# Four heads' scores at once in four PSUM banks, and one ring of three banks for everything else

### What does this kernel compute?

```python
def block(x):                                   # (4, 512, 256)
    x = x + ln(attention(ln(x)))
    return x + ln(ffn(ln(x)))                   # ln: layer norm over 256 features

def attention(x):                               # 4 heads of 64 features each
    q, k, v = heads(x @ Wq + bq), heads(x @ Wk + bk), heads(x @ Wv + bv)
    w = softmax(einsum('bdsh,bdth->bdst', q, k) / 2)
    return merge(einsum('bdst,bdth->bdsh', w, v)) @ Wo + bo

def ffn(x):                                     # N = 2048 tokens
    xf = ln(x) * gamma + beta
    cluster = argmax(sign(xf) @ cluster_sigs.T)
    tile = argmax(where(in_cluster, sign(xf) @ tile_sigs.T, -inf))
    x_slice = xf[token, 4 features of its tile]
    mn, mx = min and max of x_slice over all tokens that chose the same tile
    u = clip((x_slice - mn) / (mx - mn + 1e-8), 0, 1 - 1e-6)
    gi = clip(int(u * 16), 0, 15)
    delta = (bases[tile, j, gi] + slopes[tile, j, gi] * (u - gi / 16) * 16) * scale[tile]
    return x + scatter(delta)
```

### What was edited?

Scores now have four banks. In the slot that opens a tile PE computes the scores of all its four heads, then the four weighted sums of the tile before; the four turns to transposed weights follow in that slot and the three after it, each with the fills of its slot. DVE takes the four row maxima in the opening slot, ACT three of the four exps there and one in the next. The first tile has a layout of its own. Transposed weights and fills share one ring of three banks, used strictly in the order of PE's work. Beside it:

- DVE copies out 12 of the 64 turned matrices where it copied 20; ACT copies the others.
- The projections multiply the high part of the input with both parts of the weights before they need its low part.
- The statistics of a sequence's input are handed over by halves, each with its own call of the inverse root on POOL, and each half is normalized by itself.
- The loads: only the identity is loaded through ACT's queue, the q and k biases and the other constants go through SyncE's, and V's weights come behind the biases. The ACT split of V's weights is moved from ahead of the work into a slot.
- Warm-up transposes at the start: 20 where there were 30, and none where there were 12 before the first projection.
- The mask of not chosen tiles ("far") is made by ACT, before it copies the turned one-hot matrix, and no longer by DVE; the running extremes are updated with one addition and one minimum for both tiles and both extremes, where each tile and extreme had an instruction.
- One matmul for the tie breaks of both tiles; all the slot numbers of POSTS, PREPS and X_STEPS are new (not shown).

```diff
-WARM_UP = 30
-WARM_BETWEEN = 12
...
-TURN = 4
-WEIGH = 6
-NS, NT2, NX = 3, 2, 2
+NS, NR = 4, 3
...
-RECIP = 2
-START = {"low_q": -13, "low_k": -13, "low_v": -9, "low_o": 6, "biases": -13, "table": 0, "route_signs": -1,
-         "slope_signs": -1, "route": 1, "high_o": 3}
+RECIP = 0
+HEADS, SPREAD, LAST_SPREAD = 2, 2, 4
+START = {"low_q": -14, "low_k": -14, "low_v": -8, "low_o": 6, "high_v": -9, "biases": -13, "table": -1,
+         "route_signs": -8, "slope_signs": -6, "route": -6, "high_o": -3}
+UNIT = {"score": (0, 0, 0, 0), "max": (0, 0, 0, 0), "exp": (0, 0, 0, 1),
+        "turn": (0, 1, 2, 3), "weigh": (4, 4, 4, 4)}
+FIRST_UNIT = {"score": (0, 0, 2, 2), "max": (0, 0, 2, 2), "exp": (2, 2, 2, 3),
+              "turn": (2, 2, 2, 3), "weigh": (5, 5, 5, 5)}
+WARM_UP = 20
+WARM_BETWEEN = 0
+
+
+def slot_of(stage, g):
+
+    return g - g % H + (FIRST_UNIT if g < H else UNIT)[stage][g % H]
+
+
+def slots_of(stage):
+
+    at = {}
+    for g in range(NU):
+        at.setdefault(slot_of(stage, g), []).append(g)
+    return at
+
+
+UNITS = {stage: slots_of(stage) for stage in UNIT}
+
+
+def units_at(stage, s):
+    return UNITS[stage].get(s, [])
+
+
+def heads_slot(n):
+    return slot_of("weigh", H * n + H - 1) + HEADS
 
...
+def all_uses():
+
+    uses = []
+    for s in SLOTS:
+        uses += [("turn", g) for g in units_at("turn", s)] + fills_at(s)
+    return uses
+
+
+USES = all_uses()
+ORDER = {use: at for at, use in enumerate(USES)}
+
+
 def bank_of(name, i):
-    return ORDER[name, i] % NX
+    return ORDER[name, i] % NR
 
 
 def filled_count(name, i):
 
-    return ORDER[name, i] // NX + 1
+    at = ORDER[name, i]
+    return sum(k % NR == at % NR and USES[k][0] != "turn" for k in range(at + 1))
...
 def spread_slot(n):
 
-    return H * n + H - 1 + (WEIGH - 1 if n < NT - 1 else TURN)
+    return H * n + H - 1 + (SPREAD if n < NT - 1 else LAST_SPREAD)
 
 
 def on_dve(g):
 
-    return g % 16 in (1, 2, 7, 9, 11)
+    return g % 16 in (3, 5, 12)
...
-            for n, w in (("q", wq), ("k", wk), ("v", wv)):
+            for n, w in (("q", wq), ("k", wk)):
                 sp.dma_start(W[n][:], w.rearrange("(c p) n -> p c n", p=P)).then_inc(w_loaded[n], 16)
+            with nc.allow_non_contiguous_dma(reason="256 biases, one to a partition"):
+                for i, v in enumerate((bq, bk)):
+                    sp.dma_start(bqk[:, i, :], v.rearrange("(c p) -> p c", p=P)).then_inc(bqk_loaded, 16)
+            sp.dma_start(W["v"][:], wv.rearrange("(c p) n -> p c n", p=P)).then_inc(w_loaded["v"], 16)
+            sp.dma_start(cst[:, P:CW], consts[:, P:CW]).then_inc(consts_loaded, 16)
...
+            def not_chosen(j):
+
+                n, size = GROUPS[j]
+                act.wait_ge(onehot_ready, j + 1)
+                if j >= 2:
+                    act.wait_ge(cand_ready, j - 1)
+                act.activation(far[:, j % 2, 0:size, :], onehot[:, n:n + size, :], ACT.Identity, bias=far_off[:, 0:1],
+                               scale=-FAR).then_inc(far_ready, 1)
...
-            act.dma_start(cst[:], consts).then_inc(consts_loaded, 16)
-            with nc.allow_non_contiguous_dma(reason="256 biases, one to a partition"):
-                for i, v in enumerate((bq, bk)):
-                    act.dma_start(bqk[:, i, :], v.rearrange("(c p) -> p c", p=P)).then_inc(bqk_loaded, 16)
-
-            for n, f in (("q", 0.5), ("k", 1.0), ("v", 1.0)):
+                act.copy(probsT[:, g % NP, :], psX[bank_of("turn", g)][:]).then_inc(turned_act, 1)
+
+            act.dma_start(ident, consts[:, 0:P]).then_inc(ident_loaded, 16)
+
+            def high_part(n):
                 act.wait_ge(w_loaded[n], 16)
-                act.mul(W_hi[n][:], W[n][:], f).then_inc(w_hi_ready[n], 1)
+                act.mul(W_hi[n][:], W[n][:], 0.5 if n == "q" else 1.0).then_inc(w_hi_ready[n], 1)
+
+            high_part("q")
+            high_part("k")
...
-                if 0 <= s < NU:
-                    exp(s)
-                if 0 <= s - TURN < NU and not on_dve(s - TURN):
-                    copy_turned(s - TURN)
+                for g in units_at("exp", s):
+                    exp(g)
+                for g in units_at("turn", s):
+                    if not on_dve(g):
+                        copy_turned(g)
...
-                if i == 1:
-                    chain(ins)
-                    aggregate(lambda t: mvx[:, t, :], st6, T, x_stats)
+                chain(ins)
+                aggregate(lambda t: mvx[:, 2 * i + t, :], st6[:, 2 * i:2 * i + 2, :], 2, x_stats)
 
             def x_norm(i):
 
                 return lambda b: x_norm_of(b, i)
 
             def x_norm_of(b, i):
-                dve.wait_ge(x_rstd, b + 1)
+                dve.wait_ge(x_rstd, 2 * b + i + 1)
...
-                dve.wait_ge(onehot_ready, j + 1)
-
-                dve.tensor_scalar(far[:, j % 2, 0:size, :], onehot[:, n:n + size, :], -2 * FAR, FAR, ALU.mult, ALU.add)
...
-                dve.tensor_reduce(tmn[:, 0, 0:size], xsl[:, r, :], AX.X, ALU.min)
-                chain(dve.tensor_reduce(tmn[:, 1, 0:size], xsl[:, r, :], AX.X, ALU.max, negate=True))
-                for t in range(size):
-                    for e in range(2):
-                        ins = dve.scalar_tensor_tensor(out=acc[:, e, :], in0=far[:, j % 2, t, :],
-                                                       scalar=tmn[:, e, t:t + 1], in1=acc[:, e, :],
-                                                       op0=ALU.max, op1=ALU.min)
-                    if n + t < NT - 1:
-                        chain(ins)
-                    else:
-                        ins.then_inc(acc_ready, 1)
+                dve.tensor_reduce(tmn[:, 0:size, 0], xsl[:, r, :], AX.X, ALU.min)
+                chain(dve.tensor_reduce(tmn[:, 0:size, 1], xsl[:, r, :], AX.X, ALU.max, negate=True))
+                dve.wait_ge(far_ready, j + 1)
+                dve.tensor_tensor(cand[:, 0:size, :, :],
+                                  far[:, j % 2, 0:size, :].unsqueeze(2).broadcast_to([P, size, 2, NTILE]),
+                                  tmn[:, 0:size, :].unsqueeze(3).broadcast_to([P, size, 2, NTILE]),
+                                  ALU.add).then_inc(cand_ready, 1)
+                dve.wait_ge(cand_ready, j + 1)
+                ins = dve.tensor_tensor(acc[:, 0:size, :, :], acc[:, 0:size, :, :], cand[:, 0:size, :, :], ALU.min)
+                if j == N_GROUPS - 1:
+                    ins.then_inc(acc_ready, 1)
+                else:
+                    chain(ins)
+                if j == LAST_PAIR:
+                    chain(dve.tensor_tensor(acc[:, 0, :, :], acc[:, 0, :, :], acc[:, 1, :, :], ALU.min))
...
+            def await_bank(name, i):
+
+                at = ORDER[name, i]
+                if at >= NR:
+                    user, k = USES[at - NR]
+                    if user == "turn":
+                        copied(k)
+                    else:
+                        pe.wait_ge(*copied_out(user, k))
...
+                        pe.wait_ge(xnT_hi_ready, 2 * b + c + 1)
+                        pe.matmul(ps[:], W_lo[name][:, c, cols], xnT_hi[:, c, :], start=(c == 0), stop=False)
+                        pe.matmul(ps[:], W_hi[name][:, c, cols], xnT_hi[:, c, :], start=False, stop=False)
+                    for c in range(KC):
                         pe.wait_ge(xnT_ready, 2 * b + c + 1)
-                        ins = parts(ps[:], W_hi[name][:, c, cols], W_lo[name][:, c, cols],
-                                    xnT_hi[:, c, :], xnT_lo[:, c, :], c == 0, c == KC - 1)
+                        ins = pe.matmul(ps[:], W_hi[name][:, c, cols], xnT_lo[:, c, :], start=False,
+                                        stop=(c == KC - 1))
...
-                if g >= NS:
+                if g + 1 >= NS:
...
-                if g >= NT2:
-                    copied(g - NT2)
+                await_bank("turn", g)
                 for k in range(T):
-                    ins = pe.transpose(psT[g % NT2][:, k * P:(k + 1) * P], probs[:, g % NP, k * P:(k + 1) * P], ident)
+                    ins = pe.transpose(psX[bank_of("turn", g)][:, k * P:(k + 1) * P], probs[:, g % NP, k * P:(k + 1) * P], ident)
                 ins.then_inc(turned, 1)
...
-                if 0 <= s < NU and s % 2 == 0:
-                    score_pair(s)
-                if 0 <= s - WEIGH < NU and s % 2 == 0:
-                    weighted_pair(s - WEIGH)
+                for g in units_at("score", s)[::2]:
+                    score_pair(g)
+                for g in units_at("weigh", s)[::2]:
+                    weighted_pair(g)
                 for n in range(NT):
                     if spread_slot(n) == s:
                         spread_recip(n)
-                if 0 <= s - TURN < NU:
-                    transposes(s - TURN)
+                for g in units_at("turn", s):
+                    transposes(g)
```

More of the change, by code:

```diff
@@ L36 @@
 N_LATE = 4
+LAST_PAIR = max(j for j, (_, size) in enumerate(GROUPS) if size == 2)
 LAST_FEW = 2
@@ L69 @@
```

(85 more changed lines are left out.)

52 lines of the change are left out of this document (19 added, 33 removed), and 8 rows, old and new, of the table PREPS.

### What did one profiled run look like?

How to read it: one execution, slowest core, us unless ns; L and a number is a source line. 1 busy time by engine, 2 the same in 40 slices (tenths; PEclk the granted TensorE clock), 3 DMA queues, 4 the chain that set the end, 5 groups by cost and what they waited for, 6 DMA issues and landing times.

```text
span 225.0 us, 4611 instructions
## 1 busy us (share of the span) xinstructions
PE 185.1 (82%) x1585; PEld 145.8 (65%) x1585; DVE 175.1 (78%) x472; ACT 125.2 (56%) x291; POOL 73.1 (32%) x183
## 2 busy tenths in 40 slices
PE   2998769999999999989999999999988888783000
PEld 2976547778787778767767867877667766562000
DVE  2546885578858959985797879799798879977885
ACT  2345352865767676773857675799646863120073
POOL 0220200002002213317132545184376565254180
PEclk9999979999999999999999999999999999799555
DMA  5842000000000000000000000000000000000018
GB/s 153 226 173 93 3 1 0 3 1 0 3 0 3 0 3 0 1 1 4 3 0 0 3 0 0 4 1 3 0 0 3 0 3 3 0 3 0 0 54 319
DMA packets 5175, 6.01 MB, mean 27 GB/s; under 512 B 2081, under 2 KB 3489, under 8 KB 5153
## 3 DMA queue, kind: packets, MB, share of 16 engines
q1 hardware_dynamic: 4464, 5.56, 7.2%
q10 hardware_dynamic: 688, 0.17, 0.4%
HBM read 3.63 MB, written 2.10 MB: 25 GB/s over the span
## 4 chain that ended last, share of the span: by engine, by line
PE 53%; DVE 24%; ACT 7%; issue 5%; POOL 5%; DMA 3%; SPq 1%; DVEq 0%; ACTq 0%; POOLq 0%
PE psV L1125 11%; PE psT L1110 10%; PE psS L1092 8%; PE psX L998 6%; PE psX L1000 5%; PE psX L999 5%; DMA wv<-in_L_attn_Wv 3%; DVE nmax L685 2%; DVE rows_b L954 2%; PE psV L1031 2%; PE psT L1156 2%; ACT probsT L564 2%; DVE G L891 2%; DVE nsl L778 1%; ACT probs L557 1%
## 5 line engine op out<-in xcount | busy, mean ns | idle before, releaser
L557 ACT ACTIVATE probs<-psS,nmax 128x512 f32<-128x512 f32 x64 | 44.3, 692 | 43.9 <-DVE nmax L685 43.8
L685 DVE TENSOR_REDUCE nmax<-psS 128x1 f32<-128x512 f32 x64 | 43.1, 681 | 12.5 <-PE psS L1092 12.2
L1125 PE MATMUL psV<-probsT,V 128*64 128x128 f32 x512 | 35.0, 278 | 3.3 <-ACT probsT L564 1.4
L1110 PE MATMUL psT<-cst,probs 128*128 128x128 f32 x256 | 37.6, 279 | 0.0
L1125 PEld LDWEIGHTS psV<-probsT,V 128*64 128x64 f32 x512 | 27.6, 136 | 14.7 <-issue 9.7
L1110 PEld LDWEIGHTS psT<-cst,probs 128*128 128x128 f32 x256 | 28.7, 142 | 3.4 <-issue 3.1
L564 ACT COPY probsT<-psT 128x512 f32<-128x512 f32 x44 | 25.7, 585 | 6.5 <-PE psT L1110 5.6
L440 POOL COPY rwide<-rrec 128x256 f32<-128x256 f32 x16 | 6.9, 434 | 54.9 <-DVE rrec L696 54.9
L1156 PE MATMUL psT<-cst 128*128 128x128 f32 x103 | 18.1, 332 | 4.3 <-DMA cst<-in_shape_constants 4.3
L1156 PEld LDWEIGHTS psT<-cst 128*128 128x128 f32 x103 | 15.0, 173 | 5.0 <-DMA cst<-in_shape_constants 4.3
L1092 PE MATMUL psS<-k_lo,q_hi 64*128 64x512 f32 x64 | 16.2, 496 | 1.2 <-DVE k_lo L670 0.9
(11 more groups left out here) (168 smaller groups left out, 428.2 us busy)
## 6 DMA issues: line engine op xcount, KB each, us to landing
out_dram<-rows_b SPq DMA_DIRECT2D x8, 256.0 KB, 2.2
x_in<-in_L_attn_x SPq DMA_DIRECT2D x3, 512.0 KB, 3.1
x_in<-in_L_attn_x SPq DMA_DIRECT2D x2, 256.0 KB, 3.6
wq<-in_L_attn_Wq SPq DMA_DIRECT2D x1, 256.0 KB, 5.3
wk<-in_L_attn_Wk SPq DMA_DIRECT2D x1, 256.0 KB, 5.6
wv<-in_L_attn_Wv SPq DMA_DIRECT2D x1, 256.0 KB, 5.8
wo<-in_L_attn_Wo SPq DMA_DIRECT2D x1, 256.0 KB, 5.6
cst<-in_shape_constants ACTq DMA_DIRECT2D x1, 160.0 KB, 3.5
```

The costliest lines, as they stand in the source:

```text
L557: act.activation(probs[:, g % NP, :], psS[g % NS][:], ACT.Exp, bias=nmax[:, g % 8:g % 8 + 1], scale=1.0, accum_out=rsum[:, n % 4, h:h + 1] ...
L685: dve.tensor_reduce(nmax[:, g % 8:g % 8 + 1], psS[g % NS][:], AX.X, ALU.max, negate=True).then_inc(max_ready, 1)
L1110: ins = pe.transpose(psT[g % NT2][:, k * P:(k + 1) * P], probs[:, g % NP, k * P:(k + 1) * P], ident)
L1125: ins = pe.matmul(psV[DH * i:DH * i + DH, m * P:(m + 1) * P], V[:, b % 2, k, cols], probsT[:, (g + i) % NP, k * P:(k + 1) * P], start=(k = ...
```

### What were the times without the change?

| | |
|---|---|
| median of 3 runs | 226.93 us (226.73 to 226.94) |
| the profiled execution's own time | 226.88 us |
| span of its trace | 225.0 us |
| PE busy | 185.1 us, 82% of the span |
| DVE busy | 175.1 us, 78% |
| ACT busy | 125.2 us, 56% |
| POOL busy | 73.1 us, 32% |
| chain that ended last | PE 53%, DVE 24%, ACT 7%, issue 5%, POOL 5%, DMA 3% |

### Did it help?

The edit saved 3.7% of the run time.

The kernel takes 218.66 us (median of 4 runs, 217.22 to 218.70) against 226.83 us before: a ratio of 0.9627, 95% interval 0.9586 to 0.9667. That is 8.5 us (7.6 to 9.4) less. The profiled execution took 218.69 us, with a span of 216.9 us.

A forecast was written before the change was run, and what follows sets the result against it. The prediction took PE to bound the kernel through the attention, busy 134.4 of the 140 us from 30 to 170 us. Its sum was 226.9 - 1.75 - 1.5 - 2 + 0.5 = 222.2 us, range 218.5 to 225.8.

The forecast's parts named there:

- an earlier start: Start: V's weight load, its ACT split and 12 warm-up transposes leave the chain; 1.5 to 2 us saved, 1.75 in the sum.
- fewer idle moments from 20 to 30 us: From 20 to 30 us PE idles 3.4 us; the new first tile and halved statistics may give back 1.5 us.
- the steady attention: Steady part: four scores, then four sums cover the latency of maximum and exp, saving some 2 of 5.6 us idle.
- the ring: Turns and fills share three banks in strict order, where they had four; late copies hold up transposes, costing 0.5 us.
- PE's work taken as fixed: Attention: the change takes almost no work from PE, so its reach there is the 5.6 us that PE idles.
- The feared case: Ring stalls PE about 0.4 us in each of 16 tiles, costing 6.4 us: 228 us; slower by over 0.2% had chance 0.10.
- DVE's lighter work: 8 copies of 686 ns go to ACT at 585 ns each, which has room; no term of its own in the sum.
- The tail: After the attention: DVE drops the mask of 0.24 us, but ACT makes it ahead of its copy; counted as nothing.

### Why was the prediction right in direction and too small in size?

The prediction said 222.2 us, 4.7 us faster, by four terms: an earlier start (1.75 us), fewer idle moments from 20 to 30 us (1.5 us), fewer in the steady attention (2 us), less 0.5 us for the ring. Measured were 8.5 us, with a time of 218.66 us at the lower edge of the range of 218.5 to 225.8. The largest part of the gain was not among the four terms.

**The step that failed: PE's work taken as fixed.** The prediction held that the change takes almost no work from PE, so that in the attention only idle time could be won. But between the first and the last scores, with 1,255 records against 1,257, PE was busy 5.2 us less (143.0 to 137.8 us), and idle only 1.7 us less (9.0 to 7.3). PE's busy time depends on how often it changes from one kind of product to another. Before, each tile had two bursts of scores and two of weighted sums; after, each tile but the first has one burst of scores, and all have one of sums. When two scores and two sums were run in turn in the same slot, with everything else kept, the kernel took 222.6 us against 218.66 us, by the ratios 5.6 us more (uncertain by 1.4 us), and by the spans of the profiled executions 5.0 us; PE's busy time rose by 4.1 us with the same 1,570 records, and the first product of a score went back from a mean of 447 to 493 ns (496 before the change). That is the main cause of the measured gain: about 5 of 8.5 us, and it was not in the sum. Up to 1.5 us more of the busy time may be a stretch at half the clock that is gone. The page of the kernel before already showed the cost of a change: 496 ns for the first product of a score and 392 ns for the other two of the same size. The Trainium skill, "TensorEngine Tiling (Array Packing)", section "Key Properties", says that changing the tiling mode, and not just the tile, drains TensorE. The trace fits this for scores and sums, whose stationary tiles are 64x128 and 128x64, though it shows only the lost time and not a drain. It shows the same also without a change of shape. The first projection behind a set of turns, both with 128x128, took 0.34 us start to start (67.77 to 68.11) and the next 0.23 us:

```profile
66.67 1.28 PE L1184 MATMUL psX<-cst,probs 128*128 128x128 f32 x8
67.77 0.50 PE L1079 MATMUL psX<-xnT_hi,wq_lo 128*128 128x512 f32 x1
68.11 0.40 PE L1080 MATMUL psX<-xnT_hi,wq_hi 128*128 128x512 f32 x1
68.34 0.40 PE L1079 MATMUL psX<-xnT_hi,wq_lo 128*128 128x512 f32 x1
```

So which property of a change costs the time is left open.

**The steady attention: the cover was real, but no gain over the old order.** The prediction said that four scores and four sums are work that needs no fresh result and hide the latency of maximum and exp, and that this saves 2 us of idle time. The cover is real: with the sums moved ahead of the scores, so that nothing lies between the last score and the first turn, the kernel took 241.67 us, and from 20 to 180 us PE idled 13.1 us, in 15 waits of a turn for an exp. But before the change turns came four slots after their scores and did not wait at all (0.0 us). The cover is what makes the short distance of the new order possible. From the third tile to the last scores PE's idle time fell by 0.5 us (4.9 to 4.4), not by 2. Cutting the bursts in two over two slots, which moves the first turn as well, took 227.21 us, all of the gain, about half by busy time (4.3 us) and half by idle time (4.2 us).

**The ring: a cost, and larger than forecast as far as can be seen.** The prediction took back 0.5 us. In the changed kernel PE idles 6.2 us before the turns: 3.0 us behind exps, and 2.9 us behind copies that free a bank of the ring (1.6 us of turned weights by ACT, 1.3 us of projections by DVE). In the kernel before such waits stood before projections alone, 0.9 us in the attention (0.5 us behind V's copy, 0.4 us behind q's). The ring by itself wasn't run, since a fourth bank for it would have to come from the scores, so its share isn't separated. The feared case was 228 us by ring stalls. With the old slots on the new banks, loads and DVE work the kernel did take 229.73 us, 3.6 us above the kernel before, but not by such stalls: turns waited 0.3 us, and the 8.7 us of idle time before the sums (3.3 before the change) were spent mainly on ACT's copies of the weights that the sums need.

**The start: right, a little short.** 1.75 us were forecast; the first scores came 2.6 us earlier (17.9 to 15.3 us). With the old loads and warm-up transposes put back, they came at 16.7 us and the kernel took 2.7 us more (uncertain by 1.3 us), so these two make 1.4 of the 2.6 us in the trace. The 1.5 us more that the prediction expected from 20 to 30 us are there as idle time: from the first scores to those of the third tile PE idled 2.8 us where it idled 4.1. The third tile's scores come no sooner after the first for it, 22.4 us against 22.5, because more work is done by then (147 records against 114). What also vanished there is a stretch from 31 to 34 us at half the clock. The old start alone did not bring it back, the old order of work did (0.50 from 29 to 31 us); each was seen in one execution.

**DVE's lighter work: counted as nothing, and worth 2.9 us.** The prediction read DVE's and ACT's slack as room. With 20 instead of 12 copies, the mask and the single updates back on DVE, the kernel took 220.4 us, 2.9 us more by the ratios (uncertain by 1.4 us); PE was no busier and idled 3.2 us more, most of it before turns and sums. In an order where a maximum must be done when PE reaches a turn, DVE's queue is on the path at these points, whatever its mean load of 78%. The chain that ended last says so too: DVE holds 33% of it after the change and held 24% before.

**The tail gives back more than the last scores show.** No term stood for it. From the last scores to the turned extremes the changed kernel takes 34.2 us where it took 32.6. But the last weighted sums, before and after, moved by more than the end did (count, duration, first and last start):

```profile
L1125 PE MATMUL psV<-probsT,V x512: 272/273/324, 35.6 to 183.2; 128*64 128x128 f32 x171
L1199 PE MATMUL psV<-probsT,V x512: 272/273/324, 29.9 to 171.0; 128*64 128x128 f32 x171
```

They start 12.2 us earlier, the turned extremes 7.9 us earlier. So 4.3 us are lost between the end of the attention and the extremes, where the routing of the last tiles is left. Its slots were new as well, and which of them costs this was not tried.

The three differences (5.6, 2.7 and 2.9 us) add up to 11.2 us against 8.5. By the intervals of the ratios this excess of 2.7 us is itself uncertain by 2.6 us, and the parts need not add, so no further cost follows from it.

### What carries over to other kernels?

Busy time of TensorE isn't a constant of the work: look for a group whose first product takes longer than its equal neighbours (496 against 392 ns here), count the changes of kind, and run the same kind in longer bursts where banks allow it. Then place those bursts where they also cover the latency of the other engines: the same two bursts in the other order cost 24.7 us here. Judge idle and busy time apart when a gain comes out larger than forecast. A change in the order of work must come with the slots of everything that follows; here the new parts in the old slots took 3.6 us more than the kernel before.

### What did the runs show of the hardware beyond this?

- A burst of scores takes about 0.11 us extra in its first pair (0.33 against 0.22 us), and two scores and two sums in turn take 0.35 us more per tile than one burst of each (means of 3.88 and 3.53 us over 14 tiles), at a granted clock of 1.00, 2.4 GHz.
- Before the change PE was fully idle from 27 to 29 us, with more short gaps around, and the granted clock was 0.50, 1.2 GHz, from 31 to 34 us, while PE was busy again. In the changed kernel PE was busy 1.17 of the 3 us from 174 to 177 us, and the clock was 0.50 from 177 to 180 us, with PE busy throughout. In both cases the low stretch fell on work, not on the idle time ahead of it.
